# A graph layer's last product: two units change places, and VectorE adds one pair of blocks

### Which function is being tuned?

```python
h = jnp.maximum(_layernorm(x, axis=-1), 0.0)
x = x + _L0_gnn_ref(h, adj, ...)              # quantised layer: adj @ quant(relu(quant(h) @ quant(weight)))
h = jnp.maximum(_layernorm(x, axis=-1), 0.0)
x = x + _L1_gnn_ref(h, adj, adj)

def _L1_gnn_ref(x, Coefficient2, A):
    adj = adjacent_mat((A + A.T) * 0.5)       # adds the identity, scales rows and columns by deg ** -0.5
    y = Coefficient2 @ adj                    # Coefficient2 is the same adj, 2048 x 2048
    return y @ x
```

### What does the change do?

The third unit (`D4`, a sum of two blocks in stage_a) and the fourth (`D1`, a sum of two blocks in stage_t) of the first chunk change places. The sum in stage_t was made by four accumulating DMAs and is now made by VectorE, which adds stage_a to stage_t between its splits for the second unit. GpSimd's four accumulating DMAs into stage_a now follow these additions, since VectorE reads stage_a before they change it. The reload of stage_a for the fifth unit waits for the splits of the unit just ahead of it. Two buffers for kept results change roles with the units.

```diff
@@ -46,7 +46,7 @@
 SIDES = 7
 X11, D4, D1, X12, D2, D3, X22 = range(SIDES)
 SIDE_SLOT = {X11: 0, D4: 1, D1: 2, X12: 3, D2: 4, D3: 0, X22: 5}
-UNITS = [("a2", X11, 1), ("a1", X11, 0), ("a2", D4, 0), ("a1", D1, 0), ("a2", D3, 0), ("a1", D2, 0), ("a2", X12, 0),
+UNITS = [("a2", X11, 1), ("a1", X11, 0), ("a1", D1, 0), ("a2", D4, 0), ("a2", D3, 0), ("a1", D2, 0), ("a2", X12, 0),
          ("a1", X22, 0), ("a1", D1, 1), ("a2", D4, 1), ("a2", D3, 1), ("a1", D2, 1), ("a2", X12, 1), ("a1", X22, 1)]
 PAIRS = 4
 
@@ -243,11 +243,11 @@
             return buffer.rearrange("p m i -> p (m i)")
 
         kept_11 = [y0[:, :, :], sup[:, :, :]]
-        kept_7 = [wgt[:, 0:2, :], x_sb[:, 6:8, :]]
-        kept_5 = [x_sb[:, 0:2, :], x_sb[:, 8:10, :]]
+        kept_7 = [x_sb[:, 0:2, :], x_sb[:, 6:8, :]]
+        kept_5 = [wgt[:, 0:2, :], x_sb[:, 8:10, :]]
         kept_3 = [x_sb[:, 2:4, :], x_sb[:, 10:12, :]]
         kept_6 = [x_sb[:, 4:6, :], x_sb[:, 12:14, :]]
-        x_11, x_12, x_21, x_22 = x_sb[:, 0:2, :], x_sb[:, 4:6, :], x_sb[:, 14:16, :], wgt[:, 2:4, :]
+        x_11, x_12, x_21, x_22 = wgt[:, 0:2, :], x_sb[:, 4:6, :], x_sb[:, 14:16, :], wgt[:, 2:4, :]
 
         def quarter(k_half, i_half, c, p):
 
@@ -368,11 +368,11 @@
                 sp.wait_ge(block_lo, p + 1)
                 load_pair("a2", 0, 1, 0, p)
             for p in range(PAIRS):
-                sp.wait_ge(block_lo, 2 * PAIRS + p + 1)
+                sp.wait_ge(block_lo, 3 * PAIRS + p + 1)
                 load_pair("a2", 1, 1, 0, p)
             for p in range(PAIRS):
                 sp.wait_ge(block_lo, 4 * PAIRS + p + 1)
-                sp.wait_ge(block_summed, p + 1)
+                sp.wait_ge(block_summed, PAIRS + p + 1)
                 load_pair("a2", 1, 0, 0, p)
             sp.wait_ge(side_lo, 2 * X22 + 2)
             sp.dma_start(x_22, turned_rows(x_t, 1, 1, 1)).then_inc(x_t_loaded[3], 16)
@@ -400,7 +400,7 @@
             sp.dma_start(x_11, turned_rows(x_t, 0, 0, 1)).then_inc(x_t_loaded[0], 16)
             for p in range(PAIRS):
                 sp.wait_ge(block_lo, 10 * PAIRS + p + 1)
-                sp.wait_ge(block_summed, 2 * PAIRS + p + 1)
+                sp.wait_ge(block_summed, 3 * PAIRS + p + 1)
                 load_pair("a2", 1, 0, 1, p)
             sp.wait_ge(merged, 14)
             store_quarter(kept_5[1], 1, 1, 1)
@@ -494,21 +494,11 @@
 
             def to_second_of_sum(p):
 
-                pool.wait_ge(a2_loaded[p], 16 * 2)
+                pool.wait_ge(block_summed, p + 1)
                 add_pair("a2", 1, 1, 0, p)
 
-            def to_first_of_sum(p):
-
-                pool.wait_ge(block_lo, PAIRS + p + 1)
-                add_pair("a1", 0, 1, 0, p)
-
-            to_second_of_sum(0)
-            to_second_of_sum(1)
-            to_second_of_sum(2)
-            to_first_of_sum(0)
-            to_second_of_sum(3)
-            for p in range(1, PAIRS):
-                to_first_of_sum(p)
+            for p in range(PAIRS):
+                to_second_of_sum(p)
 
             def add_x_to(buffer, d_half, i_half, i):
                 pool.dma_start(buffer, turned_rows(x_t, d_half, i_half, 0), accum_op=ALU.add).then_inc(x_added[i], 16)
@@ -521,7 +511,7 @@
             for p in range(PAIRS):
                 to_last_of_sum(0, p)
             for p in range(PAIRS):
-                pool.wait_ge(block_summed, PAIRS + p + 1)
+                pool.wait_ge(block_summed, 2 * PAIRS + p + 1)
                 add_pair("a2", 1, 1, 1, p)
             pool.wait_ge(merged, 4)
             add_x_to(kept_5[0], 1, 1, 0)
@@ -621,12 +611,12 @@
                     act.wait_ge(a2_loaded[p], 16 * {0: 1, 4: 3, 6: 4, 10: 6, 12: 7}[u])
                 elif u == 1:
                     act.wait_ge(a1_loaded[p], 16)
-                elif u in (2, 9):
-                    act.wait_ge(a2_added[p], 16 * {2: 1, 9: 2}[u])
-                elif u in (3, 7, 13):
-                    act.wait_ge(a1_added[p], 16 * {3: 1, 7: 2, 13: 3}[u])
+                elif u in (3, 9):
+                    act.wait_ge(a2_added[p], 16 * {3: 1, 9: 2}[u])
+                elif u in (7, 13):
+                    act.wait_ge(a1_added[p], 16 * {7: 1, 13: 2}[u])
                 else:
-                    act.wait_ge(block_summed, PAIRS * {5: 0, 8: 1, 11: 2}[u] + p + 1)
+                    act.wait_ge(block_summed, PAIRS * {2: 0, 5: 1, 8: 2, 11: 3}[u] + p + 1)
                 if u == 0 and p == 0:
                     act.wait_ge(weights_used, (T - 1) * 5)
                 elif u == 0 and p == 1:
@@ -759,7 +749,7 @@
             block_hi_pair(3, 1)
             side_hi_half(X22, 0, raw(1, 1, 0))
             block_hi_pair(3, 2)
-            keep_unit(2, kept_7[0])
+            keep_unit(2, kept_5[0])
             side_hi_half(X22, 1, raw(1, 1, 1))
             block_hi_pair(3, 3)
             for u in range(4, len(UNITS)):
@@ -767,7 +757,7 @@
                     block_hi_pair(u, p)
                     if p == 2 and u == 4:
                         act.wait_ge(side_lo, 2 * D2 + 2)
-                        keep_unit(3, kept_5[0])
+                        keep_unit(3, kept_7[0])
                     if p == 2 and u == 9:
                         act.wait_ge(side_lo, 2 * X22 + 2)
                         keep_unit(8, kept_5[1])
@@ -1197,13 +1187,22 @@
             block_lo_pair(0, 3)
             dve.wait_ge(tile_read, 2 * T)
             make_side(raw(0, 1, 1), raw(0, 1, 1), raw(1, 1, 1), 4)
+            def sum_first(p):
+
+                dve.wait_ge(a2_loaded[p], 16 * 2)
+                sum_pair(p)
+
             block_lo_pair(1, 0)
             side_lo_half(D1, 0, raw(0, 1, 0))
+            sum_first(0)
             block_lo_pair(1, 1)
             side_lo_half(D1, 1, raw(0, 1, 1))
+            sum_first(1)
             block_lo_pair(1, 2)
+            sum_first(2)
+            block_lo_pair(1, 3)
+            sum_first(3)
             side_lo_half(X12, 0, raw(1, 0, 0))
-            block_lo_pair(1, 3)
             side_lo_half(X12, 1, raw(1, 0, 1))
             block_lo_pair(2, 0)
             dve.wait_ge(side_made, 4)
```

### What did one profiled run look like?

How to read it: one execution, slowest core, us unless ns; L and a number is a source line. 1 busy time by engine, 2 the same in 40 slices (tenths; PEclk the granted TensorE clock), 3 DMA queues, 4 the chain that set the end, 5 groups by cost and what they waited for, 6 DMA issues and landing times.

```text
span 485.5 us, 6518 instructions
## 1 busy us (share of the span) xinstructions
PE 475.8 (98%) x2117; PEld 377.1 (78%) x2117; DVE 348.0 (72%) x495; ACT 246.8 (51%) x389; POOL 85.9 (18%) x155
## 2 busy tenths in 40 slices
PE   6899999999999999999999999999999999999996
PEld 2467767888788888888888888888887888887885
DVE  6998887457768976665767665449978968747784
ACT  3797786776599555531231231116666333335430
POOL 3645520022510220000000000002600200700300
PEclk9999999999999999999999999999999999999999
DMA  8987568999999465555655666747992897999954
GB/s 269 347 286 276 192 209 244 323 333 269 319 301 327 145 202 203 173 190 208 202 179 178 207 211 190 239 126 173 205 264 68 203 255 258 220 244 324 271 98 167
DMA packets 45687, 110.40 MB, mean 227 GB/s; under 512 B 4192, under 2 KB 6240, under 8 KB 45664
## 3 DMA queue, kind: packets, MB, share of 16 engines
q1 hardware_dynamic: 38848, 97.27, 61.2%
q0 software_dynamic: 6528, 12.58, 14.4%
q10 hardware_dynamic: 288, 0.26, 0.2%
HBM read 105.91 MB, written 4.19 MB: 227 GB/s over the span
## 4 chain that ended last, share of the span: by engine, by line
PE 87%; DMA 7%; DVE 3%; issue 1%; ACT 1%; POOL 0%; SPq 0%; DVEq 0%; ACTq 0%
PE bank L1379 60%; PE bank L1476 23%; DMA stage_t<-in_adj_t 4%; PE bank L1337 3%; DMA stage_a<-in_adj_t 2%; DMA wgt<-in_weight 1%; PE bank L1326 1%; PE bank L1350 1%; DVE w_lo L925 0%; ACT w_hi L636 0%; DVE bn L785 0%; DVE x_sb L909 0%; SPq L309 0%; POOL stage_a L492 0%; DVE x_sb L915 0%
## 5 line engine op out<-in xcount | busy, mean ns | idle before, releaser
L1379 PE MATMUL bank<-moving,w_hi 128*128 (+1 forms) x762 | 257.1, 392 | 0.4 <-issue 0.2
L1379 PE MATMUL bank<-moving,w_lo 128*128 (+1 forms) x506 | 197.4, 390 | 0.0
L1379 PEld LDWEIGHTS bank<-moving,w_hi 128*128 128x128 f32 x762 | 143.0, 188 | 33.1 <-issue 1.5
L851 DVE TENSOR_TENSOR w_lo<-stage_t,w_hi 128x640 fp32r<-128x640 f32 (+2 forms) x78 | 78.5, 1006 | 83.0 <-ACT w_hi L585 82.6
L585 ACT ACTIVATE w_hi<-stage_t 128x640 fp32r<-128x640 f32 (+2 forms) x78 | 68.8, 882 | 126.1 <-PE bank L1379 122.0
L1379 PEld LDWEIGHTS bank<-moving,w_lo 128*128 128x128 f32 x506 | 95.0, 188 | 18.7
L1476 PE MATMUL bank<-w_hi,moving 128*128 128x512 f32 x304 | 93.9, 390 | 0.6 <-DVE w_lo L925 0.6
L1476 PEld LDWEIGHTS bank<-w_hi,moving 128*128 128x128 f32 x304 | 56.8, 188 | 13.4 <-DVE w_lo L925 1.9
L1476 PE MATMUL bank<-w_lo,moving 128*128 128x512 f32 x152 | 59.1, 389 | 0.0
L1476 PE MATMUL bank<-third_hi,moving 128*128 128x512 f32 x144 | 44.3, 389 | 0.0
L492 POOL DMA_DIRECT2D stage_a<-in_adj_t x8 | 9.9, 1240 | 180.3 <-DMA stage_a<-in_adj_t 156.5
(11 more groups left out here) (128 smaller groups left out, 456.8 us busy)
## 6 DMA issues: line engine op xcount, KB each, us to landing
stage_t<-in_adj_t SPq DMA_DIRECT2D x38, 512.0 KB, 3.9
stage_a<-in_adj SPq DMA_DIRECT2D x30, 512.0 KB, 4.9
stage_a<-in_adj_t SPq DMA_DIRECT2D x28, 512.0 KB, 8.5
stage_t<-in_adj_t SPq DMA_DIRECT2D x32, 320.0 KB, 5.1
stage_a<-in_adj SPq DMA_DIRECT2D x16, 448.0 KB, 5.8
stage_t<-in_adj_t SPq DMA_DIRECT2D x16, 384.0 KB, 5.6
stage_a<-in_adj SPq DMA_DIRECT2D x16, 384.0 KB, 5.2
stage_t<-in_adj_t POOLq DMA_DIRECT2D x12, 512.0 KB, 12.8
```

Source lines behind the costliest of these rows:

```text
L851: nc.vector.tensor_tensor(w_lo[:, j % 2, first:cols], from_transpose(c, n, j)[:, first:cols], w_hi[:, j % 2, first:cols].bitcast(F32), ALU ...
L1379: mm = nc.tensor.matmul(bank[:, t % BANKS, :], w[:, i * P:(i + 1) * P], mov, start=(first and m == 0), stop=(last and m == len(passes) - 1))
```

### How fast was the old version?

| what | value |
|---|---|
| median of three runs | 485.53 us (485.29 to 485.73) |
| the profiled execution: its own time, its span | 487.27 us, 485.5 us |
| granted TensorE clock over the span | 1.00 |
| busy: TensorE, VectorE, ScalarE, GpSimd | 475.8, 348.0, 246.8, 85.9 us |
| TensorE busy from 365 to 370 us | 4.40 of 5.00 us |
| TensorE's waits from 320 us to the end | 0.6 us, once, for VectorE's low part of a pair (L925) |
| DMA share, 335 to 365 us; 365 to 370 us | 1.04 to 1.10; 0.05 |
| VectorE busy, 330 to 345 us | 15.00 of 15.00 us |

### What happened to the run time?

The kernel needs nearly the same time, 0.39% more.

The kernel after takes 487.44 us (median of 22 runs, 486.16 to 488.38), the kernel before 485.64 us (22 runs, 484.92 to 487.43) beside it. The ratio is 1.0039, 95% interval 1.0032 to 1.0045: slower by 1.8 us, or 1.6 to 2.2 us by the interval. The profiled execution of after took 488.31 us with a span of 486.5 us; the profiled one of before had taken 487.27 us with a span of 485.5 us.

What follows compares the result with a forecast made beforehand. The prediction took TensorE to bound the last product, one pair every 2.72 us. It summed 1.8 us lost to the additions less 1.0 us won from the transfer wait: 0.8 to 0.9 us more, 486.4 us, between 485.5 and 487.4.

Steps and rivals of the forecast that it cites:

- The cost of the additions: Ahead of the third unit's first split, four VectorE additions take 4.5 us; the split ends at 351.4, making TensorE 1.8 us late.
- The 1.0 us to be won: Before the fourth unit's last pair, TensorE's wait behind an accumulating transfer goes: start possible at 368.63 instead of 369.61.
- No further loss behind the stall: After the late start, VectorE needs 2.3 us per pair of 2.72 us, so no more is lost, nor won back.
- The reload that starts a unit later: The second block's reload waits for the unit just ahead of its own, about four pairs or 10.9 us, expected to suffice.
- The strongest way to a slower end: Last remaining accumulating transfer begins near 348.5, takes 20.94 us again, lands at 369.4; its pair starts at 371.8, kernel 487.8 us.
- The range: Whole kernel: 486.4 us, between 485.5 and 487.4; chance of slower by over 0.2% 0.45, within 0.2% 0.46, faster 0.09.

### Why was the prediction wrong?

The main cause of the measured 1.8 us is VectorE's list ahead of the third unit. VectorE splits the low part off each pair before TensorE can use the pair, and it was full there (15.00 of 15.00 us from 330 to 345 us). Four additions, each 1.13 to 1.14 us in the list, moved the low part of the third unit's first pair from 345.73 to 350.08 us. TensorE was free for that pair at 349.6 us in the kernel before. Its weight loads now stood idle for 1.55 us there and for 0.33 us two pairs before. With two of the additions moved behind that low part, and later splits brought forward with them, the kernel took 485.68 us, a ratio of 0.9995 to before (0.9984 to 1.0006); with the additions left out it took 485.69 us. Four spare additions in the same places of the old kernel made the same two stalls, and their last product was as long (152.06 us, after 152.15).

- **The cost of the additions** was given as 1.8 us: the low part beginning near 350.2, TensorE starting at 351.4. The mechanism and the places were right: it began at 350.08, and the weights loaded at 351.41. Counted over the whole last product, after is 1.6 us longer than the two traces of before that have no wait for the transfer (152.15 against 150.49 and 150.55), which lies at the lower end of the measured difference (1.6 to 2.2 us). The Trainium skill's page "VectorE: DVE Perf Modes", in its section on the TRN2 errata, gives (N+151)/0.96 ns for an fp32 addition of two tensors, an estimate of 1.22 us for these 1024 columns. The trace agrees, with 1.22 us a row, but one row starts 1.13 to 1.14 us behind the other, so the time in the list is less than the time of a row.
- **The 1.0 us to be won** is the step that failed. TensorE waited for the last pair of the fourth unit, behind an accumulating transfer, and the prediction took this wait off the sum: "it began at 369.61. So about 1.0 us can be won there". The wait was real in that trace, but the trace was of an execution of 487.27 us, beside a median of 485.53. In two more traces of the same kernel, with spans of 483.9 and 483.5 us, TensorE does not wait there. With the accumulating transfers left out the kernel took 485.96 us, a ratio of 0.9995 to before (0.9978 to 1.0011): about 0.2 us, and not clear of nothing. Even in the first trace the last product was longer only by 0.6 to 0.7 us, not by 1.0; the two other traces have a wait of TensorE of 0.2 and 0.3 us near 442 us that the first has not, which would be most of the rest. Without this term the sum is 485.53 plus 1.8, or 487.3 us, and 487.44 was measured.
- **No further loss behind the stall** was right: from 355 to 370 us TensorE was busy without a break in after.
- **The reload that starts a unit later** was expected to come in time, and did: the high part of the fifth unit's first pair waited 1.57 us for TensorE and for no transfer.
- **The strongest way to a slower end**, the last remaining accumulating transfer taking 20.94 us again and landing at 369.4 us, did not happen. The four transfers were issued as late as expected, the last at 348.2 us, but they took 5.8 to 6.4 us (the row below), and ScalarE began that pair's high part at 365.51 us without waiting. The term had been priced by the longest transfer of the kernel before, 18.8 to 20.9 us in its three traces, where eight accumulating transfers fall into this stretch. With four of the eight left out and the old order kept, the longest took 8.5 us.

```profile
...
DMA to landing us min/median/max: 5.8/6.0/6.4
...
```

- **The range** ended at 487.4 because 1.0 us had been taken off in the middle of it. The median passed that end by 0.04 us only; the rise was forecast at 0.8 to 0.9 us and was 1.8.

What stays open is how often the wait occurs in the kernel before, and what it costs on the average. One trace of three has it. Three kernels have neither these transfers nor the stall: before with the transfers left out (ratio to before 0.9995), after with the additions left out (0.9990) and after with two additions moved (0.9995). That is 0.2 to 0.5 us; each interval takes in no difference, and the narrowest ends at 0.8 us. The old kernel with four spare additions came out at a ratio of only 1.0016 (1.0003 to 1.0029) to the before timed beside it, 0.8 us, where its last product is 1.5 to 1.6 us longer. A wait in some executions of before, hidden by the stall, would do that; it is not shown. In the comparison of before and after, the 1.8 us are at least as much as the stall alone, so nothing is left there for a gain.

### What carries over to other kernels?

Before a wait in a trace is booked as something to be won, compare the profiled execution's own time with the median of the timed runs. Where it is longer by more than the wait is long, as here by 1.6 us against 1.0, the wait may belong to that execution, and another trace of the same kernel helps to tell. It is a reason to look again and no proof: the profiled execution of after was 0.9 us above its median too, and its stall was real. A cost that is in the program's order, such as four operations put into a full engine's list, could be read from one trace here to 0.2 us (1.8 forecast, 1.6 over the last product). When work is moved to an engine that has room on the average, count the room ahead of the next thing that TensorE waits for. Here two additions fitted ahead of the first low part of the third unit and four did not.

### What did the runs show of the hardware?

The same accumulating transfers, in the same program, took up to 20.9, 19.7 and 18.8 us from issue to landing in three executions. With four of the eight left out of the same stretch and the order of units kept, the longest of the other four took 8.5 us; in after, where the four begin later, it took 6.4 us. Leaving out the 2.1 MB of these four (110.40 against 108.30 MB over the span) changed the time by no more than the noise (ratio 0.9995), although the DMA engines had been busy without a break from 335 to 365 us in the first trace of before. The rows from after's table of stretches (us; busy time and instructions of TensorE, weight loads, VectorE, ScalarE, GpSimd; clock; DMA share; GB/s) show how much emptier they were in after from 355 us on:

```profile
...
350.00:355.00 5.00, 3.85 (x18) 2.97 (x17) 5.00 (x6) 2.54 (x3) 0.00 (x0) 1.00 0.92 163
355.00:360.00 5.00, 5.00 (x24) 4.14 (x23) 4.66 (x5) 4.47 (x6) 0.00 (x0) 1.00 0.01 3
360.00:365.00 5.00, 5.00 (x24) 4.14 (x23) 5.00 (x5) 4.98 (x6) 0.00 (x0) 1.00 0.43 133
365.00:370.00 5.00, 5.00 (x24) 4.14 (x23) 4.62 (x5) 2.62 (x3) 0.00 (x0) 1.00 0.69 220
...
```

The first row also holds the stall, with VectorE busy for all of its 5 us and TensorE for 3.85; the three rows behind it have TensorE busy throughout.
